# Loads in slot order, attention in tiles of 128 tokens, side work in two early pieces, and x tiles normalised ahead, in a fused retention layer

## The chip, the cores and the metric

The kernel runs on the 8 cores of one Trainium2 chip, each core on its own batch element with the same program. The metric is the device time in microseconds (us) of the slowest core, the median of several executions; lower is better.

## What is computed

Each core takes x of 2048 tokens by 1024, normalises each token, runs a retention layer of 8 heads on it (keys of 128, values of 256), and multiplies the result by a gate that is an int8-style matrix product of the same normalised x:

```python
xn = _layernorm(x)                      # (x - mean) / sqrt(var + 1e-5)
q = xn @ wq; k = xn @ wk * 128 ** -0.5; v = xn @ wv; g = xn @ wg
qr = q * cos + _rotate_every_two(q) * sin          # the same for k
qk = einsum('bhik,bhjk->bhij', qr, kr) * mask      # mask[i,j] = d_h**(i-j) / norm_i, i >= j
denom = clip(abs(qk.sum(-1)), 1.0, None)
out = einsum('bhij,bhjd->bhid', qk / denom, v)
out = out * rsqrt(mean(out * out, -1) + 1e-5)
s = (silu(g) * out.reshape(b, s, 2048)) @ wo
acc = int8(round(xn / lhs_scale)) @ int8(round(rhs / rhs_scale))   # scales: row and column maxima / 127
return x + s * silu(acc * lhs_scale * rhs_scale)
```

## The kernel before

**Slots.** The program is written out for each engine by hand, with semaphores; an engine executes its instructions in the order written. The main loop has 32 slots (`u` = 0 to 31): head `u // 4`, and a quarter of 512 tokens, `u % 4`. In a slot TensorE (PE) makes six fills (`fill(u, k)`, lines 779 and 782) of eight 128x512 matmuls each into two psP banks in turn: fills 0 and 1 are q and k with tokens on the columns, fills 2 to 5 are v and g for the four tiles of 128 tokens. Between them stands the attention of the slot before (unit `a = u - 1`). ScalarE (ACT) drains the fills: `half` copies q and k into `qk`, `value_gate` copies v into `vt` and silu(g) into `gs`.

**Attention.** It works in chunks of 256 tokens, two per slot. `scores(a, c)` makes two products into psC (256 columns, and 128 for the lower right block), VectorE (DVE) multiplies them by the decay mask (`mask`, L407) into `scb`, and PE makes `outputs(a, c)`: two tiles of 128 tokens, each of a product of q with the running state (`stb`, from the second chunk of a head on, L821) and one or two with the masked scores (L828), 257 columns each (the last is the row sum). The transposed, decayed keys (`keys`, L413) make the next state in psS (`state`, L845), which ACT copies to `stb` (L659). Three psO banks hold output tiles. For each tile ACT sums squares (`squares`, L649), DVE sets a floor (`floor`, L422), POOL adds and takes the power -1/2 (`factor`, L320 and L322, for two tiles at once), and DVE multiplies by factor and gate into `zs` (`ztile`, L431). Two slots later PE transposes them (`z_unit`) through the one psT bank, and ACT copies them to `zT` (L620).

**Rope.** SP swaps the halves of q and k by two DMAs (`sw`), and DVE makes `rope_cos` (L442) and `rope_sin` (L450, L452). scores(u, 0) wait for it in the next slot.

**The head of the kernel.** SP loads all 16 x tiles (512 KB each) into `x0` one after the other, with the cos/sin table behind four and the masks behind eight. POOL loads the weights, cast from f32 to bf16 by the DMA, `wqk` and two pieces of `wvg` for a head, double-buffered. For an x tile DVE does `stats` (L386 to L389), POOL `rstd` (L312, L314), DVE `normalise` (L394), PE eight transposes into psT, ACT a copy into `xnT` (L608). Tiles 0 to 3 stand ahead of slot 0; in slots 0 to 2 DVE runs `x_group(u + 1)`, four tiles in one piece between its ztiles and the slot's later floors, and PE transposes tile 4u+4 ahead of fill 3, 4u+5 and 4u+6 behind fills 3 and 4, and 4u+7 behind fill 5. fill(u+1, 0) waits for the last copy.

**Side work.** In slots 5 to 12 DVE takes a block of 128 rows of the transposed rhs from `xs` (`side`): largest magnitude (L466), scale, division (L472), rounding (L476); PE transposes it one slot later, behind fill 5. In slots 13 to 28 it takes an x tile's maximum and minimum (L463, L464). In slots 14 and 15 `scale_rows` spreads the rhs scales by ones-matmuls through psC.

**The end.** After slot 31 come the last attention unit among the first FFN fills (L864), then 16 token tiles of the output projection (L949) and the FFN, the gate (L593) and the sum with x on POOL (L366).

Of the kernel before, what the change touches and what calls it, by code (L numbers as in the profile page):

```python
# [30 lines left out]
def _host_tables():  # L31
# [24 lines left out]
    def by_tile(a):
# [25 lines left out]
def transposes_in_order():  # L82

    uses = [("x", i) for i in range(4)]
    for u in range(NU):
# [24 lines left out]
def build_nc():  # L110
# [144 lines left out]

    def sync(s):
        for i in range(4):
            s.dma_start(out=x0[:, i, :], in_=d_x[128 * i:128 * i + 128, :]).then_inc(s_x0[i], 16)
# [43 lines left out]

    def gpsimd(g):
# [12 lines left out]
        def factor(n):  # L316

            c = (2 * n) % 8
            g.wait_ge(s_w, 2 * n + 2)
            step(g.tensor_tensor(ycl[:, c:c + 2], wcl[:, c:c + 2], ssq[:, c:c + 2], ALU.add))  # L320
# [1 line left out]
            g.tensor_tensor(fcl[:, c:c + 2], ycl[:, c:c + 2], hlf[:, 0:2], ALU.pow).then_inc(s_f, 1)  # L322

        g.dma_start(out=wqk[0], in_=d_wqk[0].rearrange("p (c f) -> p c f", c=8)).then_inc(s_wqk[0], 16)
        for k in range(2):
            g.dma_start(out=wvg[0][:, 4 * k:4 * k + 4, :],
                        in_=d_wvg[0][:, 2048 * k:2048 * k + 2048].rearrange("p (c f) -> p c f", c=4)
                        ).then_inc((s_wvg, s_wvg2)[k][0], 16)
# [670 lines left out]
```

## Time and profile before

| | |
|---|---|
| Time, median of 3 runs (range) | 668.41 us (668.14 to 668.71) |
| The profiled execution, time | 668.17 us |
| Its span, slowest core | 666.4 us (all cores 663.1 to 666.4) |
| Instructions of that core | 11965 |
| Mean granted PE clock of the cores | 0.984 to 0.987 |

Columns of a timeline row are: start, duration, engine and line, operation, output<-inputs, count; in brackets the engine's idle time just before and what ended it. A row of the chain of waits has start, duration and what was executed or waited for; eight matmuls in a row make one piece. PEld is PE's weight load, SPq an engine's queue. PE's columns of a window are busy time and, as PEclk, the clock granted, as a share of 2.4 GHz. A matmul's listed duration is its latency; how far the next one begins is its cost.

### The profile page before, as it was taken

The page shows a single profiled execution, that of the slowest core. Times are in us where ns is not written, and L with a number is a line of the kernel's source. Part 1 is how long each engine was busy: PE and PEld are TensorE (multiplying, and loading weights), DVE is VectorE, ACT ScalarE, POOL GpSimd, SP SyncE. Part 2 cuts the span into 40 slices and gives each one's busy share as a digit, 9 for nine tenths or more (in the row PEclk, how much of TensorE's full clock was granted, in tenths as well). Part 3 has the DMA queues.
Part 4 walks back from the last instruction along what each step waited for, and adds up shares of the span by engine and source line. Part 5 has one row for each costly group of instructions (what it writes and reads, how often), then busy time and mean ns, then how long its engine had stood idle before and what let it go on. Part 6 is the DMA issues. An engine that isn't in the chain of part 4 may idle for free.

```text
span 666.4 us, 11965 instructions; the slowest of 8 cores (663.1 to 666.4 us)
## 1 busy us (share of the span) xinstructions
PE 609.3 (91%) x3568; PEld 320.5 (48%) x3568; DVE 362.9 (54%) x715; ACT 285.2 (43%) x739; POOL 165.4 (25%) x224
## 2 busy tenths in 40 slices
PE   0566769999999999999999999999989999999996
PEld 0233435555555555555555555555544444444442
DVE  4266464476667665576576576565663334343421
ACT  1242544556556655454555555555552122222210
POOL 2133241223222322122223123122212222222233
PEclk9988979999999999999999999999999999999999
DMA  8990211443253253334343343375560223232212
GB/s 187 299 284 18 48 17 32 97 109 80 62 120 106 50 111 88 88 81 92 87 108 82 84 121 80 81 156 114 84 154 32 99 93 112 94 108 83 79 48 79
DMA packets 24140, 65.74 MB, mean 99 GB/s; under 512 B 3088, under 2 KB 3344, under 8 KB 23952
## 3 DMA queue, kind: packets, MB, share of 16 engines
q1 hardware_dynamic: 18080, 47.98, 23.3%
q0 software_dynamic: 5568, 16.78, 15.2%
q8 instruction: 31, 0.51, 0.3%
q10 hardware_dynamic: 432, 0.23, 0.1%
q14 instruction: 29, 0.24, 0.1%
HBM read 64.98 MB, written 8.39 MB: 110 GB/s over the span
## 4 chain that ended last, share of the span: by engine, by line
PE 87%; DMA 4%; DVE 3%; ACT 2%; issue 2%; POOL 1%; SPq 0%; POOLq 0%; DVEq 0%; ACTq 0%
PE psP L782 32%; PE psP L779 17%; PE psO L949 17%; PE psP L864 8%; PE psT L745 6%; PE psO L828 3%; DMA zt_r<-x_tm 3%; PE psO L821 2%; PE psS L845 2%; DMA sw_r<-qk_r 1%; PE psC L794 1%; ACT xn_r L608 1%; DVE bst L386 1%; DVE bst L387 1%; ACT sqj L649 1%
## 5 line engine op out<-in xcount | busy, mean ns | idle before, releaser
L782 PE MATMUL psP<-wt_r,xn_r 128*128 128x512 bf16 x1024 | 246.9, 385 | 0.0
L782 PEld LDWEIGHTS psP<-wt_r,xn_r 128*128 128x128 bf16 x1024 | 98.6, 99 | 95.7 <-issue 5.0
L779 PE MATMUL psP<-xn_r,wt_r 128*128 128x512 bf16 x512 | 123.7, 386 | 5.4 <-ACT xn_r L608 5.4
L949 PE MATMUL psO<-xn_r,zt_r 128*128 128x512 bf16 x512 | 114.9, 379 | 0.0
L320 POOL TENSOR_TENSOR ep<-ep 128x2 f32<-128x2 f32 x64 | 30.9, 482 | 312.3 <-DVE ep L422 312.3
L641 ACT CAST vt<-psP 128x256 bf16<-128x256 f32 x128 | 47.6, 372 | 108.1 <-PE psP L782 84.7
L949 PEld LDWEIGHTS psO<-xn_r,zt_r 128*128 128x128 bf16 x512 | 49.5, 98 | 57.4
L779 PEld LDWEIGHTS psP<-xn_r,wt_r 128*128 128x128 bf16 x512 | 48.8, 99 | 58.6 <-issue 9.9
L632 ACT CAST qk_r<-psP 128x512 bf16<-128x512 f32 x64 | 37.5, 585 | 84.4 <-PE psP L779 84.4
L366 POOL TENSOR_TENSOR wt_r<-sw_r,wt_r 128x512 f32<-128x512 f32 x32 | 40.5, 1265 | 125.1 <-DVE sw_r L593 125.1
L431 DVE SCALAR_TENSOR_TENSOR zs<-psO,ep,gs 128x256 bf16<-128x256 f32 x128 | 56.0, 478 | 27.8 <-POOL ep L322 27.8
L422 DVE SCALAR_TENSOR_TENSOR ep<-psO,cols 128x1 f32<-128x1 f32 x128 | 26.2, 220 | 78.8 <-ACT sqj L649 78.7
L745 PE MATMUL psT<-idb,stg 128*128 128x128 bf16 x320 | 27.5, 236 | 40.1 <-DVE stg L394 36.8
L593 DVE TENSOR_TENSOR sw_r<-psO,cs_r 128x512 f32<-128x512 f32 x32 | 22.1, 691 | 77.2 <-PE psO L949 77.2
L322 POOL TENSOR_TENSOR ep<-ep,sm 128x2 f32<-128x2 f32 x64 | 58.4, 913 | 9.5 <-POOL ep L320 0.4
L864 PE MATMUL psP<-rq,qt 128*128 128x512 bf16 x256 | 58.3, 379 | 1.3 <-DVE qk_r L525 1.3
L407 DVE TENSOR_TENSOR scb<-psC,msk 128x384 bf16<-128x384 f32 x64 | 35.6, 556 | 43.7 <-PE psC L796 43.6
L667 ACT ACTIVATE cs_r<-qk_r,sm 128x512 bf16<-128x512 f32 x32 | 22.9, 721 | 80.1 <-DVE qk_r L525 80.1
L649 ACT ACTIVATE sqj<-psO 128x256 bf16<-128x256 f32 x128 | 49.5, 387 | 8.3 <-PE psO L828 2.4
L642 ACT ACTIVATE gs<-psP 128x256 bf16<-128x256 f32 x128 | 49.9, 390 | 0.0
L745 PEld LDWEIGHTS psT<-idb,stg 128*128 128x128 bf16 x320 | 23.2, 106 | 50.5 <-issue 45.5
L864 PEld LDWEIGHTS psP<-rq,qt 128*128 128x128 bf16 x256 | 24.8, 98 | 30.3 <-issue 1.5
(67 smaller groups left out, 634.5 us busy)
## 6 DMA issues: line engine op xcount, KB each, us to landing
zt_r<-x_tm SPq DMA_DIRECT2D x16, 512.0 KB, 21.8
wt_r<-wvg POOLq DMA_DIRECT2D x16, 512.0 KB, 6.2
sw_r<-qk_r SPq DMA_DIRECT2D x64, 128.0 KB, 2.4
xs<-x_tm SPq DMA_DIRECT2D x16, 512.0 KB, 3.8
wt_r<-x_tm SPq DMA_DIRECT2D x16, 512.0 KB, 3.9
out<-wt_r SPq DMA_DIRECT2D x32, 256.0 KB, 2.0
wt_r<-wqk POOLq DMA_DIRECT2D x8, 512.0 KB, 6.2
xs<-rhsT SPq DMA_DIRECT2D x8, 512.0 KB, 4.5
```

What stands on the lines that cost most here:

```text
L322: g.tensor_tensor(fcl[:, c:c + 2], ycl[:, c:c + 2], hlf[:, 0:2], ALU.pow).then_inc(s_f, 1)
L366: g.tensor_add(xh, gt[:, hf, :], xh).then_inc(s_fot, 1)
L431: v.scalar_tensor_tensor(zs[:, 1024 * p + 256 * i:1024 * p + 256 * i + 256], ps_o[t % 3][:, 0:256], fcl[:, t % 8:t % 8 + 1], gs[:, 1024 * ...
L632: s.copy(qk[:, u % 2, 512 * b:512 * b + 512], ps_p[b][:, 0:512]).then_inc(s_drn, 1)
L641: s.copy(vt[:, VW * (4 * p + k):VW * (4 * p + k) + 256], b[:, 0:256])
L642: s.activation(gs[:, 1024 * p + 256 * k:1024 * p + 256 * k + 256], b[:, 256:512], AF.Silu).then_inc(s_drn, 1)
L649: s.activation(sqj, ps_o[t % 3][:, 0:256], AF.Square, scale=1.0 / (16.0 * EPS ** 0.5), accum_out=ssq[:, t % 8:t % 8 + 1]).then_inc(s_sq, 1)
L745: ins = t.transpose(ps_t[:, 128 * j:128 * j + 128], src, idb)
L779: ins = t.matmul(b[:, 0:512], wqk[h % 2][:, c, 128 * k:128 * k + 128], xnT[:, tg, c, :], start=(c == 0), stop=(c == NC - 1))
L782: ins = t.matmul(b[:, 0:512], xnT[:, tg, c, 128 * (k - 2):128 * (k - 2) + 128], wvg[h % 2][:, c, :], start=(c == 0), stop=(c == NC - 1))
L864: ins = t.matmul(ps_p[hf][:, 0:512], qt[:, 1024 * (i % 2) + 128 * c:1024 * (i % 2) + 128 * c + 128], rq[:, 1024 * c + 512 * hf:1024 * c + ...
L949: ins = t.matmul(ps_o[n % 3][:, 0:512], zT[:, c, 128 * i:128 * i + 128], wo[:, c, 512 * hf:512 * hf + 512], start=(c == 0), stop=(c == 15))
```

## The change

It does the following. (1) SP loads in the order of the slots: x 0 to 3, head 0's weights in f32 into buffers that are idle at that time (`wqk_f` in `rq_r`, `wvg_f` in the place of x tiles 12 to 15), a quarter of the cos/sin table, x 4 to 7, the small tables; x 8 to 11 and the rest of the table behind slot 0's swap, x 12 to 15 behind slot 1's and behind the casts. ACT and DVE cast head 0's weights, a half each. POOL loads the other heads' as before, but head 1's in slots 1 and 2. (2) The attention works in tiles of 128 tokens: one 128-column score product, one output tile of two products, one state step and one state copy per tile, behind fills 1 to 4; masks, decay tables and the factor are per tile. (3) The side work is two pieces, the first ahead of mask 1, the second ahead of mask 2 of a slot. (4) Statistics and normalisation of tiles 4 to 15 are spread over DVE's list, up to two tiles ahead of the slot whose PE list transposes them; PE transposes 4u+4 behind fill 3, 4u+5 behind fill 4, 4u+6 and 4u+7 behind fill 5. (5) ACT loads its function table early, by a silu on one column.

```diff
     def sync(s):
-        for i in range(4):
-            s.dma_start(out=x0[:, i, :], ...).then_inc(s_x0[i], 16)
-        s.dma_start(out=cs[:, :], in_=d_cs).then_inc(s_cs, 16)
...
+        x_loads(s, 0)
+        s.dma_start(out=wqk_f, in_=d_wqk[0]).then_inc(s_wf[0], 16)
+        for k in range(2):
+            s.dma_start(out=wvg_f[:, 2048 * k:2048 * k + 2048], in_=d_wvg[0][:, 2048 * k:2048 * k + 2048]
+                        ).then_inc(s_wf[1 + k], 16)
+        s.dma_start(out=cs[:, 0:1024], in_=d_cs[:, 0:1024]).then_inc(s_cs[0], 16)
+        x_loads(s, 1)
...
+            if u == 0:
+                s.dma_start(out=cs[:, 1024:4096], in_=d_cs[:, 1024:4096]).then_inc(s_cs[1], 16)
+                x_loads(s, 2)
+            if u == 1:
+                s.wait_ge(s_cA, 2)
+                s.wait_ge(s_cD, 2)
+                x_loads(s, 3)
...
     def gpsimd(g):
...
+            if u >= 2:
+                factor(4 * u - 5)
             if u >= 1:
-                factor(2 * u - 2)
+                factor(4 * u - 4)
+                factor(4 * u - 3)
...
+            if u >= 3:
+                factor(4 * u - 2)
...
     def vector(v):
...
-        for u in range(NU + 1):
+        for u in range(1, NU + 1):
             a = u - 1
+            i = 4 * u + 6
+            mask(4 * a)
+            keys(a)
+            if a >= 1:
+                floor(4 * a - 1)
+                ztile(4 * a - 1)
+            if u == NU:
+                quantise(2)
+            side_first(u)
+            mask(4 * a + 1)
             if u < NU:
                 rope_cos(u)
+            floor(4 * a)
+            side_second(u)
...
+            mask(4 * a + 2)
+            ztile(4 * a)
+            floor(4 * a + 1)
             if u < 3:
-                x_group(u + 1)
-            side(u)
+                stats(i)
+            mask(4 * a + 3)
+            ztile(4 * a + 1)
+            if u < 3:
+                normalise(i)
+            floor(4 * a + 2)
+            if u < 3:
+                stats(i + 1)
+            if u < NU:
+                rope_sin(u)
...
+            if u < 3:
+                normalise(i + 1)
+            if u == 1:
+                stats(12)
+                stats(13)
+            ztile(4 * a + 2)
+            if u == 1:
+                normalise(12)
+                normalise(13)
...
     def scalar(s):
...
+            if a >= 0:
+                state(4 * a)
                 squares(4 * a)
+            value_gate(u, 0)
+            if a >= 0:
+                state(4 * a + 1)
                 squares(4 * a + 1)
...
+            value_gate(u, 2)
+            if a >= 0:
+                state(4 * a + 3)
+                squares(4 * a + 3)
             if u < 3:
                 x_tile(4 * u + 5)
...
             if u >= 2:
                 z_unit(u - 2)
             value_gate(u, 3)
...
     def tensor(t):
...
+        def tile_step(a, i):
+            if a >= 0:
+                outputs(a, i)
+                state(a, i)
+                if i < 3:
+                    scores(a, i + 1)
...
             fill(u, 1)
+            tile_step(a, 0)
+            fill(u, 2)
             if a >= 0:
-                outputs(a, 0)
-                state(a, 0)
-            fill(u, 2)
+                outputs(a, 1)
+                state(a, 1)
...
             if a >= 0:
-                scores(a, 1)
+                scores(a, 2)
+            fill(u, 3)
+            tile_step(a, 2)
             if u < 3:
                 x_tile(4 * u + 4)
-            fill(u, 3)
+            fill(u, 4)
+            tile_step(a, 3)
             if u < 3:
                 x_tile(4 * u + 5)
...
             fill(u, 5)
             if u < 3:
+                x_tile(4 * u + 6)
                 x_tile(4 * u + 7)
```

In the changed kernel `outputs(a, i)` makes, for tile `i` of the unit, the product of q and the state (not for a head's first tile), waits for mask `4a + i`, and makes the product with the masked scores; `state(a, i)` adds one tile's keys and values.

## Rows read from the trace of the kernel before

**Rows 1.** the page: busy us and shares; the chain by engine

```profile
PE 609.3 (91%) x3568; PEld 320.5 (48%) x3568; DVE 362.9 (54%) x715; ACT 285.2 (43%) x739; POOL 165.4 (25%) x224
...
PE 87%; DMA 4%; DVE 3%; ACT 2%; issue 2%; POOL 1%; SPq 0%; POOLq 0%; DVEq 0%; ACTq 0%
```

**Rows 2.** busy time by stretch (us, PE, PEld, DVE, ACT, POOL, PEclk, DMA, GB/s)

```profile
27.27:49.82 22.55, 17.03 (x80) 7.61 (x81) 10.93 (x19) 7.53 (x14) 5.62 (x9) 0.92 0.96 299
49.82:73.96 24.14, 16.77 (x101) 9.31 (x102) 14.98 (x30) 9.97 (x24) 8.04 (x13) 0.86 0.08 14
73.96:100.08 26.12, 17.43 (x110) 9.80 (x111) 14.98 (x30) 10.83 (x25) 8.06 (x13) 0.87 0.21 41
100.08:480.11 380.03, 377.41 (x2314) 206.13 (x2315) 239.31 (x501) 208.04 (x610) 93.13 (x137) 1.00 0.41 92
480.11:666.40 186.29, 176.65 (x933) 84.57 (x931) 71.37 (x109) 43.50 (x61) 44.07 (x37) 1.00 0.27 88
```

**Rows 3.** the chain of waits, 0 to 120 us (start, duration, what)

```profile
2.43 17.60 DMA zt_r<-x_tm
...
27.27 6.51 PE psP L779 x16
...
63.30 3.41 PE psP L782 x8
...
68.26 1.73 PE psP L782 x8
```

**Rows 4.** one stretch of plain loads alone, columns as in Rows 2

```profile
26.00:28.00 2.00, 0.75 (x3) 0.28 (x3) 0.00 (x0) 1.01 (x1) 0.00 (x0) 1.00 1.05 356
```

**Rows 5.** timeline of DVE and PE in slot 0

```profile
35.15 0.69 DVE L386 BATCH_NORM_STATS2 bst<-zt_r 128x6 f32<-128x512 f32 x1
...
39.66 0.77 PE L745 MATMUL psT<-idb,stg 128*128 128x128 bf16 x8 [4.17 <-DVE stg L394]
...
44.88 0.81 DVE L394 TENSOR_SCALAR stg<-zt_r,mv,sm 128x1024 bf16<-128x1024 f32 x1 [0.90 <-POOL sm L314]
...
47.86 0.61 PE L745 MATMUL psT<-idb,stg 128*128 128x128 bf16 x8
...
49.82 1.89 PE L779 MATMUL psP<-xn_r,wt_r 128*128 128x512 bf16 x8 [1.35 <-ACT xn_r L608]
```

**Rows 6.** the chain of waits, 95 to 140 us: what small PE pieces cost

```profile
114.87 0.11 PE psC L794
...
117.09 0.11 PE psO L828
...
123.65 0.45 PE psT L745 x8
```

**Rows 7.** timeline of DVE, POOL and PE in slots 8, 21, 22, 30, 31

```profile
173.45 1.21 DVE L466 TENSOR_REDUCE sm<-xs 128x1 f32<-128x1024 f32 x1
...
175.29 0.75 DVE L472 TENSOR_SCALAR xs<-xs,sm 128x1024 f32<-128x1024 f32 x1
...
350.10 1.15 POOL L322 TENSOR_TENSOR ep<-ep,sm 128x2 f32<-128x2 f32 x1
...
353.63 0.68 DVE L413 TENSOR_TENSOR kts<-psT,cols 128x512 bf16<-128x512 bf16 x1
...
359.41 1.21 DVE L463 TENSOR_REDUCE sm<-xs 128x1 f32<-128x1024 f32 x1
...
360.54 1.21 DVE L464 TENSOR_REDUCE sm<-xs 128x1 f32<-128x1024 f32 x1
...
458.11 0.27 PE L828 MATMUL psO<-vt,scb 128*128 128x257 bf16 x1 [0.55 <-DVE scb L407]
...
477.44 0.22 DVE L422 SCALAR_TENSOR_TENSOR ep<-psO,cols 128x1 f32<-128x1 f32 x1 [0.34 <-ACT sqj L649]
...
477.81 0.19 POOL L320 TENSOR_TENSOR ep<-ep 128x2 f32<-128x2 f32 x1 [3.15 <-DVE ep L422]
...
478.15 0.69 POOL L322 TENSOR_TENSOR ep<-ep,sm 128x2 f32<-128x2 f32 x1
```

More of the change, by code:

```diff
@@ L314, in rstd, with factor @@
             g.tensor_tensor(rsd[:, i:i + 1], rsd[:, i:i + 1], hlf[:, 0:1], ALU.pow).then_inc(s_rs, 1)
[L316 to L320, printed above, removed]
+        def factor(t):
+            c = t % 8
+            g.wait_ge(s_w, t + 1)
+            step(g.tensor_tensor(ycl[:, c:c + 1], wcl[:, c:c + 1], ssq[:, c:c + 1], ALU.add))
             g.wait_ge(s_p, npl[0])
[L322 to L328, printed above, removed]
+            g.tensor_tensor(fcl[:, c:c + 1], ycl[:, c:c + 1], hlf[:, 0:1], ALU.pow).then_inc(s_f, 1)
         g.wait_ge(s_init, 1)
@@ L453, in rope_sin, with side_tile, side_first @@
                             ALU.add).then_inc(s_rope, 1)
-        def side(u):
+        def side_tile(n):
+            return xs[:, 1024 * (n % 2):1024 * (n % 2) + 1024]
+        def side_first(u):
             n = u - R0
@@ L474, in side @@
             v.wait_ge(s_v, nv[0])
[L476 to L478 removed]
+            v.tensor_scalar(dst, xt, MAGIC, MAGIC, ALU.add, ALU.subtract).then_inc(s_side, 1)
         def diagonals(g):
@@ L581, in vector @@
                 quantise(3)
-            if a >= 0:
-                ztile(4 * a + 2)
-                ztile(4 * a + 3)
+        floor(4 * NU - 1)
+        ztile(4 * NU - 1)
         ffn_drain(2)
@@ L668, in silu @@
                              scale=ls[:, i:i + 1]).then_inc(s_g2, 1)
-        for i in range(4):
+        s.wait_ge(s_init, 2)
+        s.activation(ep[:, 32:33], hlf[:, 0:1], AF.Silu)
+        for i in range(3):
             x_tile(i)
-        s.wait_ge(s_init, 2)
+        s.wait_ge(s_wf[0], 16)
+        s.copy(wqk[0][:, 0:4, :], wqk_f[:, 0:1024].rearrange("p (c f) -> p c f", c=4)).then_inc(s_cA, 1)
+        x_tile(3)
+        s.wait_ge(s_wf[2], 16)
+        s.copy(wvg[0][:, 4:8, :], wvg_f[:, 2048:4096].rearrange("p (c f) -> p c f", c=4)
+               ).then_inc(s_cA, 1)
         for u in range(NU):
@@ L709, in scalar @@
         q_tile(1)
+        state(4 * a)
         squares(4 * a)
+        state(4 * a + 1)
         squares(4 * a + 1)
-        state(2 * a)
         z_unit(NU - 2)
         silu(0)
+        state(4 * a + 2)
+        squares(4 * a + 2)
         q_tile(2)
-        squares(4 * a + 2)
         squares(4 * a + 3)
@@ L835, in state @@
+        def state(a, i):
+            h = a // 4
+            n = 4 * a + i
             p = a % 2
-            if cc == 7:
+            ti = n % 16
+            if ti == 15:
                 return
-            if 7 * h + cc:
-                t.wait_ge(s_st, 7 * h + cc)
-            if c == 0:
+            if 15 * h + ti:
+                t.wait_ge(s_st, 15 * h + ti)
+            if i == 0:
                 t.wait_ge(s_tD, T_DVE[("k", a)])
-            for j in range(2):
-                ko = 512 * p + 128 * (2 * c + j)
-                vo = VW * (4 * p + 2 * c + j)
-                ins = t.matmul(ps_s[:, 0:257], kts[:, ko:ko + 128], vt[:, vo:vo + 257],
-                               start=(cc == 0 and j == 0), stop=(cc == 6 and j == 1),
-                               skip_group_check=True)
```

284 lines of the change are left out of this document (144 added, 140 removed).

## The prediction, made before the changed kernel was run

> **What bounds the kernel now.** I read the page first: TensorE (PE) is busy for 91% of the span and carries 87% of the chain that ended last; no other engine has over 54% [rows 1]. Then busy time and clock by stage [rows 2]: from 100 us on PE is busy all the time at full clock (377.4 of 380.0 us in slots 3 to 31). The holes are ahead of that: nothing is projected before 27.27 us, and slots 0, 1 and 2 take 22.6, 24.1 and 26.1 us against about 12.8 for a later one. So two questions decide: what the new head costs, and whether the late slots, which only PE bounds now, stay so.
>
> The chain of waits of the head [rows 3] shows the first: 17.6 us wait for x tiles 0 to 3, whose loads share the DMA engines with all of x and with head 0's weights. The first 16 projections run at half speed (6.51 us for 16, against 1.73 us for eight later). In each of slots 0 to 2 PE stands for 4 to 6 us while VectorE (DVE) does statistics and normalisation, and the next fill takes 3.4 us, half speed, the lower clock of 1.2 GHz; the clock granted over these slots is 0.86 to 0.92 [rows 2].
>
> **The change, part 1: loads in order of need.** Ahead of the first fill SP now loads x 0 to 3 (2.1 MB) and head 0's q/k weights in f32 (1.05 MB), then v/g (2.1 MB) and the second quarter of x. Plain loads moved 356 GB/s [rows 4], so an x tile takes 1.5 us. Estimates: x 0 lands at 5.5 us, x 3 at 10, q/k at 13, v/g by 19.5, x 4 to 7 at 22 to 26. Then DVE leads: its group of four tiles ran 10.5 us from the first statistics to the end of the last normalisation (35.15 to 45.69) [rows 5], so x 3 is normalised at 16.0. ScalarE (ACT) copies x 2, casts half of the q/k weights (about 1.0 us, sized like its 1024-column copies) and copies x 3: first fill at 19.0 instead of 27.27, **-8.3 us**. Bounds: 16.5 if the cast hides, 24 if the loads run at 200 GB/s. The other casts (about 1.9 us on ACT, 2.3 on DVE) lie beside the first two fills; without that cover they cost at most 4. POOL loses three cast loads ahead of its first rstd and issues head 1's in slots 1 and 2, behind rstd steps; slot 4 needs them, some 20 us on. SP's new wait for the casts in slot 1 holds back x 12 to 15 and the swaps behind it, but the casts are done in slot 0: nothing. The swap DMAs of slot 0 no longer stand behind eight x tiles, but x 8 to 11 stand behind them.
>
> **Part 2: slots 0 to 2.** Statistics and normalisation run up to two tiles ahead, so the 4 to 6 us pauses ahead of fill 3 go. What is late next: tiles 4u+6 and 4u+7 both come behind the last fill, with one psT buffer: transposes 0.45 [rows 6], ACT's drain of the last fill (about 0.6) and copy (1.0), transposes 0.6, copy 1.0 and four handoffs: 3.9 us in which nothing is projected, against 1.96 now (47.86 to 49.82) [rows 5]. Slot 0: two fills at half clock 6.5, four at 1.73 are 6.9, two transposed tiles 0.9, end 3.9: 18.2. Slot 1: six fills 10.4, attention 1.75, two tiles 0.9, end 4.5 (tile 11 is normalised 0.6 late, behind rope): 17.6. Slot 2: 10.4 + 1.75 + 0.9, z transposes 0.45 and 2.0 of waiting for ACT's copy of tile 13, 0.4 for a mask behind the statistics, end 3.9: 19.8. Sum 55.6 against 72.8: **-17.2 us** (bounds -10 and -19). Slot 3 starts at 74.6 instead of 100.08.
>
> **Part 3: PE columns.** A 257-column matmul costs 0.11 us, scores 0.11 for 256 columns; 128 columns cost 0.056 (eight transposes in 0.45) [rows 6]. Outputs: 304 matmuls become 248 (per head and slot pair of 256 tokens, 2 x 1 + 3 products become 2 x 2). States: 112 become 120. Scores: 64 of 256 and 64 of 128 columns become 128 of 128. So 48 x 0.11 + (64 x 0.167 - 128 x 0.056) = 8.8 us over the kernel, 0.27 per slot; slots 3 to 31 hold 29 of the 32 units: **-7.8 us**. An ordinary slot becomes 12.58, before stalls.
>
> **Part 4: DVE's order.** This gives back. Take zero at a slot's first fill. Scores 0 follow at 1.73, mask 0 starts at 2.06 (0.2 long), keys at 2.28; keys took 0.60 to the next instruction [rows 7]. Then come floor(4a-1) and, right behind it, ztile(4a-1), which needs POOL's factor of that very floor. Floor 0.22, handoff 0.15, POOL 0.19, gap 0.15, POOL 0.69, handoff 0.1 [rows 7]; with one column for two the pow is perhaps 0.1 shorter. So 1.4 us in which DVE waits: ztile at 4.3, free at 4.7. Now side_first, 1.13 from one reduction to the next [rows 7], and only then mask(4a+1), at 5.8. Queued behind: rope, the floor, the second side piece, masks 2 and 3. PE wants mask 1 at 5.96 (fills 0 to 2 and attention, its first output product done); it has it at 5.8 + 0.29 + 0.15 (the end of a mask to PE, 457.96 to 458.11) [rows 7] = 6.24. Stall 0.27 in the 16 slots with an x tile, and 0.07 at mask 2 behind the second reduction: 16 x 0.34 = 5.4.
>
> The 8 slots with a block of rhs do more: their first piece is the reduction and two small steps, 1.84 from the reduction at 173.45 to what follows at 175.29 [rows 7], of which the last handoff falls away: 1.70 for 1.13, so mask 1 is 0.84 late; the second piece (0.75, the rounding 0.69 and a handoff) makes mask 2 late by 0.40. And state 3 and squares 3 now stand on ACT ahead of the z copy (0.29 + 0.38): the copy ends 0.2 after fill 5, and the rhs transposes wait for that. 8 x 1.44 = 11.5. Slots 3, 4 and 29 to 31 have no side piece: mask 1 at 4.7 is early. Together **+16.9 us**. From below: 0, if the pieces fit under a fill. From above: POOL's factor at the 1.15 us of a busy DVE [rows 7] and 0.51 for the sum adds 0.9 per slot in 24 slots. I take the idle-DVE rows, since DVE stands idle just then.
>
> PE's other new waits have cover: states must be copied within one fill (1.73), and ACT has them copied 0.8 early or more; POOL's eight small steps per slot instead of four are some 5 of 12.6 us. If ACT were a microsecond later, each tile step would stall by the 0.2 that is left.
>
> **Part 5: tail.** 186.3 us from the last fill [rows 2], all but 20 unchanged. One unit saves 0.27; tile steps interleave with the FFN fills, and DVE's order there trades one wait for another: **-0.3** (bounds -2, +2). The scale rows of slots 14 and 15 (about 2 us each) stay.
>
> Sum: -8.3 - 17.2 - 7.8 + 16.9 - 0.3 = -16.7. The profiled execution took 668.17 (span 666.4 and 1.8 around it), 0.24 under the median of 668.41. 668.17 - 16.7 = **651.5**, or 651.7 against the median; the difference is below what I can size.
>
> **Rivals.**
> (a) The side pieces hide: POOL's factor is quicker, or mask 1 comes in time. For it: DVE is busy only 54%. Against it: the order is fixed and the factor cannot begin before its floor. Then part 4 is 0: 634.6.
> (b) The clock falls at the slot ends of slots 0 to 2. For it: a pause of 4.17 us ahead of 39.66 [rows 5] was followed by a fill at half speed, as the one in [rows 3], and the new one is 3.9 us with only transposes in it. Against it: pauses of 1.35 with transposes around them were followed by 1.73. Three fills at 3.41 for 1.73 [rows 3]: +5.0, 656.5. The Trainium skill, "TensorE: Matmul & The Clock Gate", section "Loop structure matters more than you think", says that pauses between matmul bursts, set by the loop nest, let the array go cold; by that rule this rival is the result, and the rows so far agree for the longer pauses alone.
> (c) The change doesn't do what it says of the loads: the 16 engines are full either way, f32 weights bring more bytes in, and x 4 to 7 land late. At 200 GB/s the first fill is at 24 and slot 0 loses 3 more: 659.5. Against it: 356 GB/s in plain loads.
> (d) Slower: POOL's factor runs at its slow rows (0.51 and 1.15), though DVE waits. Place: floor(4a-1) to ztile(4a-1) in the 24 side slots. Price: 0.9 x 24 = 21, giving 672.6. It decides once that stretch is over 2.2 us for 1.4: 18.2 us over 24 slots are 0.76 each. The slow rows had DVE running two-input operations beside them, which speaks against it.
>
> **How the numbers follow.** Forecast 0.47, its own range 645 to 656 (tail and cast bounds). (a) 0.18, (b) 0.20, (c) 0.09, (d) 0.06. The range 636 to 663 takes in the forecast, (b), most of (c) and the part of (a) where some stall is left; outside are the rest of (a), (d) and a bad (c), under 0.2 together. A difference under 0.2% (1.3 us) can't be told from none: only where (c) and (d) come half, 0.03. Slower 0.06; faster 0.91.
>
> **What would show it.** Part 1: the first fill near 19 us. Part 2: slots 0 to 2 at 18, 18, 20 us, no pause ahead of fill 3, and two waits of PE for ACT's x copies at each slot's end. Part 3: 128-column scores only, 248 output matmuls, 12.5 us in slots 3 and 4. Part 4: in slots 5 to 28 PE waits for the mask under the second output, about 0.3 us with x tiles and 0.8 with rhs blocks, and DVE waits for POOL behind the first floor; x slots near 12.9, rhs slots near 14.5. Wrong if mask waits are missing (a), if eight matmuls take 3.4 us after a slot's end (b), if DVE waits for x tiles after 20 us (c), if POOL's pow takes over 1 us behind the first floor (d).

## The result: 660.2 us, half of the gain that was forecast

The changed kernel takes 660.16 us (median; 659.88 to 661.11) where the kernel before takes 668.45 on the same chip: ratio 0.9875, interval 0.9862 to 0.9889, or -8.3 us. The forecast was -16.7 in the profiled execution and 651.5 us. The time is inside the range and on the side that was named, but half of the gain is missing. The profiled execution took 659.88 us; its slowest core is core 7. In some executions the cores of one die, or two of them, show a lower granted clock and take longer; the ratios below leave these out, and as the profiled execution of e8_poolw was one, on cores 0 and 1 (0.953 and 0.942), its row in the table is of cores 2 to 7. The page of the changed kernel, busy time and the chain by engine (answers to [rows 1]):

```profile
PE 610.9 (93%) x3520; PEld 312.1 (47%) x3520; DVE 358.1 (54%) x773; ACT 300.7 (46%) x806; POOL 196.3 (30%) x349
...
PE 82%; DVE 5%; issue 4%; DMA 3%; POOL 2%; ACT 2%; SPq 1%; POOLq 0%; DVEq 0%; ACTq 0%
```

Busy time by stage: slots 0, 1, 2, slots 3 to 31, and the rest; columns as in [rows 2], whose rows these answer:

```profile
21.12:41.39 20.27, 15.34 (x80) 7.19 (x81) 13.17 (x24) 9.66 (x15) 5.25 (x10) 0.95 0.93 291
41.39:62.00 20.61, 16.88 (x100) 9.02 (x101) 13.96 (x30) 10.12 (x26) 6.56 (x15) 0.83 0.37 118
62.00:83.40 21.40, 17.02 (x108) 9.30 (x109) 12.77 (x29) 11.14 (x27) 9.15 (x18) 0.90 0.32 57
83.40:474.54 391.14, 381.29 (x2270) 198.90 (x2271) 235.02 (x553) 219.33 (x668) 125.44 (x253) 1.00 0.41 91
474.54:658.00 183.46, 176.34 (x931) 84.54 (x931) 70.29 (x111) 43.96 (x63) 45.32 (x43) 1.00 0.28 90
```

The stages give the whole difference, step by step:

| step of the forecast | forecast, us | slowest core after, less [rows 2] |
|---|---|---|
| 1: first fill | -8.3 | 21.12 - 27.27 = -6.2 |
| 2: slots 0 to 2 | -17.2 | 62.3 - 72.8 = -10.5 |
| 3 and 4: slots 3 to 31 | -7.8 + 16.9 = +9.1 | 391.1 - 380.0 = +11.1 |
| 5: rest | -0.3 | 183.5 - 186.3 = -2.8 |
| sum | -16.7 | -8.4 |

Three views show where the missing 8 us are. First, PE at the ends of slots 0 and 1 (start, duration, what, and in brackets the idle time before it and what ended that):

```profile
33.91 1.89 PE L878 MATMUL psP<-wt_r,xn_r 128*128 128x512 bf16 x8
37.01 0.61 PE L833 MATMUL psT<-idb,stg 128*128 128x128 bf16 x8 [1.21 <-DVE stg L427]
39.13 1.01 PE L833 MATMUL psT<-idb,stg 128*128 128x128 bf16 x8 [1.51 <-DVE stg L427]
41.39 3.57 PE L875 MATMUL psP<-xn_r,wt_r 128*128 128x512 bf16 x8 [1.25 <-ACT xn_r L683]
...
54.82 1.89 PE L878 MATMUL psP<-wt_r,xn_r 128*128 128x512 bf16 x8
56.65 0.61 PE L833 MATMUL psT<-idb,stg 128*128 128x128 bf16 x8
59.73 1.01 PE L833 MATMUL psT<-idb,stg 128*128 128x128 bf16 x8 [2.48 <-DVE stg L427]
62.00 3.57 PE L875 MATMUL psP<-xn_r,wt_r 128*128 128x512 bf16 x8 [1.25 <-ACT xn_r L683]
```

Between the last fill and the next PE does two transposed tiles in some 5.5 us, and the next eight matmuls are listed at 3.57 us where eight before the pause are listed at 1.89; from start to start that is 3.37 (41.39 to 44.76) for 1.73. The granted clock from 41.39 to 44.9 is 0.50, the lower level of 1.2 GHz. Rival (b) has come in. Second, DVE's waits in the head (same columns):

```profile
7.17 0.69 DVE L419 BATCH_NORM_STATS2 bst<-zt_r 128x6 f32<-128x512 f32 x1 [3.21 <-DMA zt_r<-x_tm]
9.54 0.69 DVE L419 BATCH_NORM_STATS2 bst<-zt_r 128x6 f32<-128x512 f32 x1 [0.77 <-DMA zt_r<-x_tm]
...
26.78 0.69 DVE L419 BATCH_NORM_STATS2 bst<-zt_r 128x6 f32<-128x512 f32 x1 [6.00 <-DMA zt_r<-x_tm]
```

On this core x 0 is there at 7.17 us, not 5.5, and x 4 at 26.78, not 22. Third, an ordinary slot with an x tile, DVE, POOL and PE together:

```profile
349.32 0.18 POOL L349 TENSOR_TENSOR ep<-ep 128x1 f32<-128x1 f32 x1 [3.58 <-DVE ep L455]
349.65 0.56 POOL L351 TENSOR_TENSOR ep<-ep,sm 128x1 f32<-128x1 f32 x1
...
350.31 0.48 DVE L464 SCALAR_TENSOR_TENSOR zs<-psO,ep,gs 128x256 bf16<-128x256 f32 x1 [1.14 <-POOL ep L351]
...
350.71 1.21 DVE L498 TENSOR_REDUCE sm<-xs 128x1 f32<-128x1024 f32 x1
...
351.84 0.28 DVE L440 TENSOR_TENSOR scb<-psC,msk 128x128 bf16<-128x128 f32 x1
351.91 0.27 PE L911 MATMUL psO<-stb,qkr 128*128 128x257 bf16 x1
...
352.26 0.27 PE L915 MATMUL psO<-vt,scb 128*128 128x257 bf16 x1
```

DVE stands 1.14 us for POOL's factor of the floor just done, does the z step and the reduction, and only then mask 1 (351.84); PE's second product (352.26) follows the end of that mask. This slot takes 12.92 us, as forecast (12.9).

### The profile page after: what moved, and what is told of

Same layout as the page of the kernel before. It is cut to its first block, busy times and chain, and to the rows that moved or that the text cites. A ratio compares the mean times of both kernels' runs of the same rounds, so it can differ in the third digit from the quotient of the medians.

```text
span 658.0 us, 12635 instructions; the slowest of 8 cores (652.3 to 658.0 us)
## 1 busy us (share of the span) xinstructions
PE 610.9 (93%) x3520; PEld 312.1 (47%) x3520; DVE 358.1 (54%) x773; ACT 300.7 (46%) x806; POOL 196.3 (30%) x349
## 3 DMA queue, kind: packets, MB, share of 16 engines
q0 software_dynamic: 5136, 15.21, 14.2%
## 4 chain that ended last, share of the span: by engine, by line
PE 82%; DVE 5%; issue 4%; DMA 3%; POOL 2%; ACT 2%; SPq 1%; POOLq 0%; DVEq 0%; ACTq 0%
PE psP L878 29%; PE psO L1040 17%; PE psP L875 15%; PE psP L956 8%; PE psT L833 5%; DMA zt_r<-x_tm 3%; PE psO L915 3%; PE psS L931 2%; PE psO L911 2%; DVE sm L500 1%; PE psC L890 1%; POOL ep L351 1%; ACT xn_r L683 1%; DVE scb L440 1%; DVE bst L419 1%
## 5 line engine op out<-in xcount | busy, mean ns | idle before, releaser
L878 PE MATMUL psP<-wt_r,xn_r 128*128 128x512 bf16 x1024 | 241.6, 379 | 0.1
L878 PEld LDWEIGHTS psP<-wt_r,xn_r 128*128 128x128 bf16 x1024 | 93.8, 97 | 93.4 <-issue 0.3
L349 POOL TENSOR_TENSOR ep<-ep 128x1 f32<-128x1 f32 x128 | 35.7, 279 | 268.6 <-DVE ep L455 268.6
L464 DVE SCALAR_TENSOR_TENSOR zs<-psO,ep,gs 128x256 bf16<-128x256 f32 x128 | 61.7, 482 | 69.0 <-POOL ep L351 68.4
L351 POOL TENSOR_TENSOR ep<-ep,sm 128x1 f32<-128x1 f32 x128 | 86.3, 674 | 18.5 <-POOL ep L349 0.4
L440 DVE TENSOR_TENSOR scb<-psC,msk 128x128 bf16<-128x128 f32 x128 | 36.8, 287 | 86.8 <-PE psC L890 86.7
L956 PE MATMUL psP<-rq_r,qt 128*128 128x512 bf16 x256 | 58.4, 379 | 0.0
L734 ACT ACTIVATE stb<-psS 128x257 bf16<-128x257 f32 x120 | 47.6, 397 | 5.0 <-PE psS L931 5.0
L915 PE MATMUL psO<-vt,scb 128*128 128x257 bf16 x128 | 34.8, 272 | 7.9 <-DVE scb L440 6.4
L956 PEld LDWEIGHTS psP<-rq_r,qt 128*128 128x128 bf16 x256 | 24.8, 98 | 28.8
```

The costliest lines, as they stand in the source:

```text
L351: g.tensor_tensor(fcl[:, c:c + 1], ycl[:, c:c + 1], hlf[:, 0:1], ALU.pow).then_inc(s_f, 1)
L464: v.scalar_tensor_tensor(zs[:, 1024 * p + 256 * i:1024 * p + 256 * i + 256], ps_o[t % 3][:, 0:256], fcl[:, t % 8:t % 8 + 1], gs[:, 1024 * ...
L734: s.activation(stb[:, VW * (m % 2):VW * (m % 2) + 257], ps_s[:, 0:257], AF.Copy, scale=float(D_H[h] ** (128.0 * (i + 1) - 1024.0))).then_i ...
L878: ins = t.matmul(b[:, 0:512], xnT[:, tg, c, 128 * (k - 2):128 * (k - 2) + 128], wvg[h % 2][:, c, :], start=(c == 0), stop=(c == NC - 1))
L915: t.matmul(o, scb[:, 128 * (n % 2):128 * (n % 2) + 128], vt[:, vo:vo + 257], start=(ti == 0), stop=True).then_inc(s_oF, 1)
L956: ins = t.matmul(ps_p[hf][:, 0:512], qt[:, 1024 * (i % 2) + 128 * c:1024 * (i % 2) + 128 * c + 128], rq[:, 1024 * c + 512 * hf:1024 * c + ...
```

## The experiments

All are edits of the changed kernel; times are ratios to the kernel before, run beside them, and a difference of 0.0015 is 1 us. "Slots" are spans from the first fill of one slot to that of the next in the timeline of PE, median of the eight cores:

| kernel | ratio (interval) | first fill at | slot 0 | slot 1 | slot 2 | slot 3 | slots 4 to 30 |
|---|---|---|---|---|---|---|---|
| changed | 0.9875 (0.9862-0.9889) | 20.7 | 18.9 | 20.2 | 21.3 | 14.2 | 364.2 |
| e1_warm | 0.9822 (0.9809-0.9835) | 20.3 | 18.4 | 18.6 | 19.6 | 12.6 | 364.9 |
| e11_warm_wo | 0.9799 (0.9786-0.9812) | 20.2 | 18.4 | 18.8 | 19.6 | 12.6 | 363.9 |
| e3_xearly | 0.9830 (0.9816-0.9844) | 20.3 | 18.9 | 19.7 | 19.5 | 12.6 | 364.2 |
| e2_swap | 0.9619 (0.9602-0.9636) | 19.7 | 18.6 | 20.0 | 21.3 | 14.3 | 347.5 |
| e4_pool | 1.0006 (0.9997-1.0016) | 19.4 | 18.8 | 20.1 | 21.4 | 14.3 | 372.4 |
| e5_light | 0.9853 (0.9837-0.9869) | 19.6 | 16.8 | 20.0 | 21.3 | 14.3 | 364.1 |
| e8_poolw (cores 2 to 7) | 0.9942 (0.9924-0.9960) | 25.4 | 17.3 | 19.4 | 21.4 | 14.1 | 364.1 |
| e6_swap_xearly | 0.9572 (0.9559-0.9585) | 19.6 | 19.2 | 19.6 | 19.6 | 12.6 | 347.3 |
| e7_swap_xearly_warm | 0.9548 (0.9535-0.9561) | 20.2 | 18.6 | 18.7 | 19.1 | 12.6 | 347.2 |
| e9_order | 0.9562 (0.9548-0.9575) | 20.4 | 18.9 | 19.3 | 19.1 | 12.6 | 347.5 |
| e10_warm0 | 0.9561 (0.9547-0.9574) | 19.2 | 22.3 | 18.0 | 19.1 | 12.6 | 348.1 |
| e12_best_wo | 0.9520 (0.9508-0.9532) | 20.2 | 19.1 | 18.6 | 19.1 | 12.6 | 347.1 |

Each span is from one execution. Nine of these kernels have the same program up to the first fill (the changed one, e1, e11, e3, e2, e4, e6, e7 and e12), and their first fills lie at 19.4 to 20.7 us, so a difference of up to 1.3 us in that column is scatter.

**The clock at the slot ends: extra matmuls in the pause.**

```diff
+        def warm(u, k):
+            t.wait_ge(s_drn, 6 * u + 5)
+            for c in range(k):
+                t.matmul(ps_p[0][:, 0:512], wqk[0][:, c, 0:128], xnT[:, u, c, :],
+                         start=(c == 0), stop=(c == k - 1))
...
                 x_tile(4 * u + 6)
+                warm(u, 6)
                 x_tile(4 * u + 7)
+                warm(u, 4)
```

> The changed kernel with ten extra matmuls of 512 columns in each pause at the end of slots 0 to 2 (six between the transposes of x tiles 4u+6 and 4u+7, four behind the latter; their result is overwritten by the next fill). In the changed kernel fill 0 of slots 1, 2 and 3 took 3.57, 3.57 and 3.47 us for its eight matmuls where a fill at the full clock takes 1.73. Theory 1 (the pause lowers the clock to 1.2 GHz, nothing else makes these fills slow): the three fills take 1.73 us again, 3 x 1.8 = 5.4 us less in all, about 654.8 us, and the pause itself stays as long as it was. Rival (the fills are slow for another reason, their weights or their data come late, or the clock falls through these matmuls too): fill 0 stays at 3.5 us and the time is the changed kernel's, 660.2, or up to 1 us more where the extra matmuls push the last transposes back.

0.9822: 3.5 us less than the changed kernel. PE at the end of slot 0 (core 1):

```profile
35.23 1.46 PE L885 MATMUL psP<-xn_r,wt_r 128*128 128x512 bf16 x6
36.91 0.61 PE L833 MATMUL psT<-idb,stg 128*128 128x128 bf16 x8 [0.22 <-DVE stg L427]
37.35 1.03 PE L885 MATMUL psP<-xn_r,wt_r 128*128 128x512 bf16 x4
38.76 1.89 PE L875 MATMUL psP<-xn_r,wt_r 128*128 128x512 bf16 x8 [0.39 <-ACT xn_r L683]
```

More work on PE, and the kernel is faster. No fill 0 of slots 1 to 3 is slow any more, on any core, and slots 1, 2 and 3 are 1.6 us shorter each: 4.9 together (the 1.8 a fill that was expected set a listed 3.57 against 1.73 from start to start). The end shows only 3.5 of it; where the rest went is in e11_warm_wo.

**What took part of it back: the output weights' load.** In e1_warm the slowest core lost 2.4 us in slot 30 (15.02 for 12.57), where DVE stands for the swapped halves of q and k:

```profile
443.36 0.69 DVE L483 TENSOR_TENSOR sw_r<-sw_r,cs_r 128x1024 bf16<-128x1024 bf16 x1 [4.22 <-DMA sw_r<-qk_r]
```

The edit moves the 1 MB loads of slots 29 to 31 behind the slot's first two factors on POOL:

```diff
-            if u >= 29:
-                k = u - 29
-                g.wait_ge(s_fill, 6 * u)
...
+            if u == NU:
+                wo_load(u)
...
                 factor(4 * u - 4)
                 factor(4 * u - 3)
+            if 29 <= u < NU:
+                wo_load(u)
```

> As e1_warm, with the loads of the output weights (1 MB each, GpSimd's queue) of slots 29 to 31 issued in the middle of the slot, behind the factors of its first two tiles, instead of at its start. In e1_warm, whose fills 0 of slots 1 to 3 were at the full clock, the slowest core lost some 2.2 us again in slot 30 (15.02 us for 12.5): VectorE waited 4.22 us for the halves of q and k swapped by DMA, while the 1 MB load was under way, and four of the eight cores show over 3 us there. Theory 1 (the swap is late because the 1 MB load starts at the same time; this took back part of what the clock gave): VectorE's wait falls under 1.5 us, slots 4 to 30 take 364.1 on every core, 1.3 to 2.2 us less than e1_warm: ratio 0.979 to 0.980. Rival 1 (the load of x for the output, 1.5 MB on SP's queue from slot 28, is what is in the way): the wait of 3 to 4 us stays, ratio 0.982. Rival 2 (the later load meets the next slot's swap): the wait moves to slots 31 and 32, ratio 0.982.

0.9799, another 1.5 us less (0.3 to 2.7 by the two intervals). No core waits for a swap in these slots now, and slots 4 to 30 take 363.9 to 364.0 on all eight. The same step of DVE on core 1 follows its predecessor at once:

```profile
440.35 0.68 DVE L487 TENSOR_TENSOR sw_r<-sw_r,cs_r 128x1024 bf16<-128x1024 bf16 x1
```

With this the clock's price reaches the end: 0.9875 - 0.9799 = 0.0076, 5.1 us, rival (b)'s +5.0. The later load was not run without the extra matmuls; slot 30 of the changed kernel takes 12.57 us on its slowest core and at most 13.08 on the others, so alone it had little to give there.

**The pause itself: x tiles one fill earlier in slots 1 and 2.**

```diff
             if a >= 0:
                 scores(a, 2)
+            if 1 <= u < 3:
+                x_tile(4 * u + 4)
             fill(u, 3)
...
-                x_tile(4 * u + 4)
+                x_tile(4 * u + 4 + (u > 0))
...
             fill(u, 5)
+            if u == 0:
+                x_tile(6)
             if u < 3:
-                x_tile(4 * u + 6)
                 x_tile(4 * u + 7)
```

> The changed kernel with the x tiles of slots 1 and 2 transposed one fill earlier (4u+4, 4u+5, 4u+6 behind fills 2, 3, 4; only 4u+7 at the slot's end); slot 0 is as it was. Theory 1 (two staged tiles at the slot's end make the pause of 5.5 us, of which one tile is about 1.9, and the pause makes the next fill slow): slots 1 and 2 are 1.9 us shorter each, and where the shorter pause keeps the clock, 1.8 each besides; about -4 to -7 us, 653 to 656. Rival 1 (the x tiles are not there earlier: VectorE normalises them late, so TensorE stands for them behind fills 2 to 4 instead): within 1.5 us of 660.2. Rival 2 (the pause stays over what the clock bears): -3 us and fill 0 still at 3.5.

0.9830, 3.0 us less: under theory 1's 4 to 7, at rival 2's number. Slots 2 and 3 gain 1.8 and 1.7, slot 1 only 0.5. The end of slot 2 (core 6) has one tile and one short pause, and the fill behind it, of which one record is missing, is at full clock:

```profile
78.30 0.61 PE L840 MATMUL psT<-idb,stg 128*128 128x128 bf16 x8
80.40 1.67 PE L882 MATMUL psP<-xn_r,wt_r 128*128 128x512 bf16 x7 [1.49 <-ACT xn_r L687]
```

Slot 3's gain is the clock: its fill 0 is at full speed on all cores. Behind slot 1 the fill is still slow, at least in part, on every core but core 7, as rival 2 had it, and with one tile less at its end slot 1 gained little: PE waits 2.03 us for DVE ahead of the last tile there (core 7). In slot 2 the shorter pause did give something: 18.57 us on core 7, with fill 0 at full clock and one tile at its end, against 19.62 in e1_warm, at full clock with two. That is 1.05, not 1.9.

**DVE's order: the z step behind the first side piece.**

```diff
             if a >= 1:
                 floor(4 * a - 1)
-                ztile(4 * a - 1)
             if u == NU:
                 quantise(2)
             side_first(u)
+            if a >= 1:
+                ztile(4 * a - 1)
             mask(4 * a + 1)
```

> The changed kernel with one edit of VectorE's order: the z step of the last tile of the slot before (t = 4a-1) stands behind the side work's first piece instead of ahead of it. In the changed kernel VectorE waits 1.14 us for GpSimd's factor there (x slots), with mask 1 behind it. Theory 1 (the slots with side work are longer because this wait pushes mask 1 back, and TensorE stands for mask 1): the 16 slots with x work go from 12.91 to about 12.57 us and the 8 with rhs work from 14.1-14.5 to about 13.0, together -5 to -15 us: about 650 us. Rival (VectorE has too much to do between mask 0 and mask 1 whatever it waits for, or the z step done later makes the evacuation of z late in its place): within 2 us of 660.2.

0.9619: 17.1 us less, from three lines. The same place of a slot as above (core 5):

```profile
333.18 1.21 DVE L498 TENSOR_REDUCE sm<-xs 128x1 f32<-128x1024 f32 x1
333.42 0.18 POOL L349 TENSOR_TENSOR ep<-ep 128x1 f32<-128x1 f32 x1 [3.59 <-DVE ep L455]
333.74 0.56 POOL L351 TENSOR_TENSOR ep<-ep,sm 128x1 f32<-128x1 f32 x1
...
334.40 0.48 DVE L464 SCALAR_TENSOR_TENSOR zs<-psO,ep,gs 128x256 bf16<-128x256 f32 x1
334.80 0.28 DVE L440 TENSOR_TENSOR scb<-psC,msk 128x128 bf16<-128x128 f32 x1
...
336.12 0.27 PE L916 MATMUL psO<-vt,scb 128*128 128x257 bf16 x1
```

The reduction lies over POOL's factor, the z step waits for nothing, mask 1 begins 2.59 us behind mask 0 (332.21) and not 3.72 (351.84 less 348.12), and PE waits for no mask in slots 5 to 28. Slots with x take 12.46 to 12.58 (12.8 to 13.3, mostly 12.91), apart from 13 to 15, which also have rhs transposes or scale rows; those with rhs take 12.7 to 13.3 (14.0 to 14.6). By the medians of the cores the 16 slots with x lose 6.9 us together and the 8 with rhs 9.9.

**The same wait, made longer.** One addition more in POOL's factor of each unit's last tile:

```diff
             g.wait_ge(s_w, t + 1)
+            if t % 4 == 3:
+                step(g.tensor_tensor(ycl[:, c:c + 1], wcl[:, c:c + 1], ssq[:, c:c + 1], ALU.add))
+                g.wait_ge(s_p, npl[0])
             step(g.tensor_tensor(ycl[:, c:c + 1], wcl[:, c:c + 1], ssq[:, c:c + 1], ALU.add))
```

> The changed kernel with one instruction more on GpSimd: the addition ahead of the factor of each unit's last tile is done twice (its shorter rows take 0.18 to 0.19 us, its longer ones about 0.5). Theory 1 (VectorE's z step of that tile waits for this factor with mask 1 behind it, so GpSimd's chain is on the path of every slot with side work): 0.2 to 0.5 us in each of these 24 slots, 5 to 12 us more than the changed kernel's 660.2. Rival (the factor is done when VectorE comes to the z step, and it is the length of the z step itself, done ahead of mask 1, that counts): within 1 us of 660.2.

1.0006 (0.9997 to 1.0016), 8.8 us more: slots with x mostly take 13.25 (+0.33), those with rhs 14.3 to 14.9 (+0.33), slots 4 and 29, without side work, 12.46 as before. 24 x 0.33 = 7.9. The added row is 0.19 long and starts 0.32 behind the first, so its length and its handoff reach PE whole (POOL, core 3):

```profile
355.35 0.18 POOL L350 TENSOR_TENSOR ep<-ep 128x1 f32<-128x1 f32 x1 [3.58 <-DVE ep L458]
355.67 0.19 POOL L352 TENSOR_TENSOR ep<-ep 128x1 f32<-128x1 f32 x1
356.00 0.56 POOL L354 TENSOR_TENSOR ep<-ep,sm 128x1 f32<-128x1 f32 x1
```

**The loads at the start: undo them, lighten them, reorder them.** e8_poolw gives head 0's weights back to POOL's converting transfers; the two v/g loads and the four casts go like the line shown:

```diff
-        s.dma_start(out=wqk_f, in_=d_wqk[0]).then_inc(s_wf[0], 16)
...
+        head_wqk(g, 0)
+        head_wvg(g, 0, 0)
+        head_wvg(g, 0, 1)
```

> The changed kernel with part 1 undone for head 0's weights: they are loaded and converted by GpSimd's three transfers as in the kernel before, beside the x tiles, and the f32 loads on SP's queue and the four conversions are gone; the order of the other loads is the changed one. Theory 1 (the first fill was late in the kernel before because these transfers share the DMA engines with the first x tiles, and the f32 loads behind them are what brings it forward): the first fill goes from 19-21 us back to 25-27, and of these 6 us most reach the end: 664 to 667. Rival 1 (x tiles 4 to 7 are there earlier, as they no longer stand behind the weights, and slots 0 and 1 take 2 to 3 us back): 662 to 663. Rival 2 (the slot order of the other loads alone made the first fill earlier): 660, with the first fill at 19 to 21.

0.9942: these loads are worth 0.0067, 4.5 us (3 to 6 by the intervals): theory 1's end, though slots 0 and 1 take back 1.6 and 0.8 of the 4.7 by which the first fill moves (25.4), as rival 1 had it. By the medians of the table only 2.3 us are left at slot 4. The median core of the executions behind the ratio takes 659.2 to 659.5 us, that of the changed kernel's 655.2 to 656.8, which lies between; all of it is far from 8.3. e5_light leaves out 1 MB:

```diff
-        for k in range(2):
...
+        s.dma_start(out=wvg_f[:, 0:2048], in_=d_wvg[0][:, 0:2048]).then_inc(s_wf[1], 16)
```

> The changed kernel without the load of the second half of head 0's v/g weights (1 MB); the first half is converted in its place, so that the v and g of head 0 are computed with half of their weights replaced. Theory 1 (at the start the loads set the pace: the first slots are late because x tiles 4 to 7 stand behind these weights in the queue): 1 MB at about 300 GB/s is 3.5 us, so x tiles 4 to 7 land some 3.5 us earlier, VectorE's wait of 6.0 us ahead of tile 4 shrinks by as much, and slot 0 loses its lateness of 2 us and slot 1 some 1 us: -2 to -3 us, about 657.5. Rival (slots 0 and 1 are long because of VectorE's own work on the x tiles, not of their landing): under 0.7 us.

0.9853, 1.5 us less: slot 0 loses 2.1 us and slot 1 nothing, and DVE's wait for x 4 on core 7 falls from 6.00 to 0.71, so slot 0 does wait for the landing of x 4 to 7. The two intervals overlap (0.9862 to 0.9869): the place is shown, the size at the end is not sharp. e9_order puts x 4 and 5 ahead of the second half of the weights, on top of e7_swap_xearly_warm below:

```diff
         for k in range(2):
...
+            if k == 1:
+                s.dma_start(out=cs[:, 0:1024], in_=d_cs[:, 0:1024]).then_inc(s_cs[0], 16)
+            for i in range(4 + 2 * k, 6 + 2 * k):
+                s.dma_start(out=x0[:, i, :], in_=d_x[128 * i:128 * i + 128, :]).then_inc(s_x0[i], 16)
-        s.dma_start(out=cs[:, 0:1024], in_=d_cs[:, 0:1024]).then_inc(s_cs[0], 16)
-        x_loads(s, 1)
```

> As e7_swap_xearly_warm, with the loads at the start in another order: x tiles 4 and 5 stand in SP's queue ahead of the second half of head 0's v/g weights (1 MB) and the first piece of the cos/sin table, not behind them. Nothing is left out. In e7 x tile 4 landed at 24.56 us and VectorE idled 4.15 us for it, and from there its chain over tiles 4 to 7 runs to the end of slot 0 (12.3 us to the transposes of tile 7). Theory 1 (the landing of x tiles 4 and 5 behind these weights is what makes slot 0 19 us long in place of 17): VectorE's wait shrinks by 2.5 to 3.5 us and slot 0 by 1.5 to 3: ratio 0.951 to 0.9525, 635.5 to 637 on the scale of the 668.4 of the kernel before, against 638.2 for e7. Rival (the second half of the weights becomes late in its place, and fill 2 of slot 0 stands for it, or the loads of a pair of cores share a rate so that tiles 4 and 5 only trade places with it): the same as e7 within 0.7 us.

0.9562 against 0.9548: nothing gained. DVE has x 4 at 20.57, but now ACT stands 4.32 us for the second half of the weights, and the evacuations of q and k are behind it in its queue (core 3, timeline of all engines up to 29 us):

```profile
20.57 0.69 DVE L425 BATCH_NORM_STATS2 bst<-zt_r 128x6 f32<-128x512 f32 x1 [0.18 <-DMA zt_r<-x_tm]
...
25.12 1.90 ACT L761 CAST wt_r<-zt_r 128x2048 bf16<-128x2048 f32 x1 [4.32 <-DMA zt_r<-wvg]
26.93 1.07 ACT L714 CAST qk_r<-psP 128x512 bf16<-128x512 f32 x2
...
27.87 1.46 PE L888 MATMUL psP<-wt_r,xn_r 128*128 128x512 bf16 x6 [0.75 <-ACT qk_r L714]
```

e10_warm0 adds, to e9_order, three matmuls behind each transposed tile ahead of the first fill:

```diff
+        t.wait_ge(s_init, 2)
         for i in range(4):
             x_tile(i)
+            for c in range(3):
+                t.matmul(ps_p[0][:, 0:512], idb, vt[:, 0:512], start=(c == 0), stop=(c == 2))
```

> As e9_order, with three extra matmuls of 512 columns (identity times the v buffer, overwritten later) behind the transposes of each of x tiles 0 to 3, ahead of the first fill. In e7 the first two fills took 5.05 us for sixteen matmuls, in the changed kernel's slowest core over 6, where sixteen take 3.6 at the full clock. Theory 1 (the clock is at 1.2 GHz there because TensorE did only transposes before it, and nothing later hides that): 1.4 to 2.5 us less than e9_order. Rival (VectorE's chain over x tiles 4 to 7, which starts at the landing of tile 4, sets the end of slot 0, so faster first fills only wait longer there): the first two fills in 3.6 us, slot 0 ends where it did, the time within 0.7 us of e9_order's.

0.9561: the rival's time, but not its way. The first two fills take 3.6 us and start 1.2 earlier (which is within the scatter); PE then stands 4.26 us for ACT (core 6), and the next two fills are slow in their place (6.44 us, granted clock 0.55):

```profile
19.46 3.61 PE L885 MATMUL psP<-xn_r,wt_r 128*128 128x512 bf16 x15 [0.60 <-ACT xn_r L690]
27.33 6.44 PE L888 MATMUL psP<-wt_r,xn_r 128*128 128x512 bf16 x16 [4.26 <-ACT qk_r L714]
```

Slot 0 therefore ends later, 22.3 us long for 18.9, and slot 1 is 1.3 shorter. The slow pair of fills was moved, not removed, so what the clock alone is worth in the head isn't shown. Of the edits of the head, taking bytes away shortened slot 0; another order and warm first fills only moved the waits.

**Together.** e6_swap_xearly joins e2_swap and e3_xearly, e7_swap_xearly_warm adds the extra matmuls (as in e1_warm in slot 0, four ahead of and four behind the last x tile in slots 1 and 2), e12_best_wo the later output weights; they have no other edits.

> The edits of e2_swap and e3_xearly together: the z step of the last tile of the slot before stands behind the first side piece, and the x tiles of slots 1 and 2 are transposed one fill earlier. The two touch different slots, so their gains should add: ratio to the kernel before 0.9619 - (0.9875 - 0.983) = 0.957, about 640 us. Rival (they meet in slots 1 and 2, where the moved z step and the earlier x tiles both want VectorE between masks 1 and 3): no better than e2_swap, 643.

0.9572 (0.9559 to 0.9585), as the sum had it.

> As e6_swap_xearly, with the extra matmuls of e1_warm in the pauses (six and four at the end of slot 0, four and four at the ends of slots 1 and 2, where only one x tile is left there). Theory 1 (what is left at the slot ends after e6 is the clock at the end of slots 0 and 1): fill 0 of slots 1 and 2 at 1.7 to 1.9 us, 1.5 to 3 us less than e6_swap_xearly: about 638. Rival (the pauses are too short by then for the clock to fall, and the extra matmuls now push the last transpose back): the same as e6 or up to 1 us more.

0.9548: 1.6 us less, theory 1; fill 0 of slots 1 and 2 is at full clock on all cores. The extra matmuls cost something where they aren't needed: slot 2 takes 19.1 us, and 18.57 on the two cores of e6_swap_xearly whose fill 0 of slot 2 is at full clock without them.

> As e7_swap_xearly_warm, with the same edit of the output weights' loads as in e11_warm_wo. In e7 the cores that end slot 0 late show no wait in slots 28 to 31 (347.1 us for slots 4 to 30), the others 348.0 to 348.6. Theory 1 (as for e11): 347.1 on every core, and 0 to 1 us less than e7, ratio 0.9535 to 0.9548. Rival (as for e11): 0.955.

0.9520: 1.9 us less than e7_swap_xearly_warm (0.7 to 3.1 by the two intervals), and 347.1 us for slots 4 to 30 on every core: theory 1 by the trace, its 0 to 1 us a little small. By the ratio this is 636.3 us on the scale of 668.4: 24 us under the changed kernel, and 32 under the kernel before.

## Why the prediction was half right

**Part 4 and part 3 held.** Slots with x came out mostly at 12.91 (12.9), with rhs at 14.0 to 14.6 (14.5), without side work at 12.46 to 12.57 (12.58; 29/32 of 8.8 is 8.0, not 7.8), and the two rows that carried the argument, a wait of DVE for POOL behind the first floor and a PE wait under the second output, are there. The mechanism was priced at +16.9; taking it away gave -17.1, and lengthening it gave what was added. That the sum fits so closely is partly luck: the slots with x were worth 6.9 for 5.4, those with rhs 9.9 for 11.5. Rival (a), that the side pieces hide, and (d), a slow POOL, are out: POOL's pow took 0.56 behind the first floor.

**Part 2 failed at one assumption:** that a pause of 3.9 us with two transposed tiles in it keeps the clock, and fill 0 of slots 1 to 3 takes 1.73. On the slowest core it takes 3.37. That was rival (b), held at 0.20, with its place and its price (+5.0; 4.9 in the slots of e1_warm, 5.1 at the end of e11_warm_wo). The sum should have had it: [rows 5] had a pause of 4.17 with a slow fill behind it, and 1.35 was the only pause shown to be harmless; 3.9 is nearer to the first. The Trainium skill, "TensorE: Matmul & The Clock Gate", section "Loop structure matters more than you think", says that the loop nest determines whether matmuls stay warm, and shows a long wait for a DMA between matmuls as what makes PE cold. The trace agrees, though the waits here are for DVE and ACT: a fill listed at 3.57 us behind the pause, and at 1.89 with matmuls in it. And the pause was longer than 3.9: 5.5 us, because tile 4u+7 came late from DVE (1.5 and 2.5 us of waiting, and 1.2 for tile 4u+6 in slot 0), which the step had at 0 for slot 0 and 0.6 for slot 1. With a warm clock slot 1 is still 18.6, not 17.6; slot 2 is 19.6, as forecast (19.8).

**Part 1 failed at the load rate and at what follows from it.** 356 GB/s was read from a stretch in the middle of the head [rows 4]; on core 7 of the changed kernel the loads move 203 GB/s from 2 to 7 us and 307 to 322 from 12 to 27, x 0 lands 1.7 us late, and the first fill is at 21.1, where 19.0 was forecast. Not every core is late: on cores 0, 4 and 6 DVE has x 0 at 4.9 to 5.1 us and the first fill comes at 18.9 to 19.3, as forecast; on the others x 0 comes at 5.6 to 7.5 and the first fill at 20.6 to 21.1. Why they differ stays open, and the slowest core counts. Slot 0 then waits for x 4 on every core (22.95 to 26.78). This is rival (c), at a third to a half of its 8 us. The step also booked the whole 8.3 us as gain; e8_poolw shows 1.6 and 0.8 of the first fill's move given back in slots 0 and 1, because x 4 to 7 stand behind the weights.

**Part 5** was too small: -2.8 for -0.3, a little over its bound. Before, a wait of 1.31 for DVE stood ahead of the third FFN fill; in the changed tail the fills run on with a tile step between each two. No run isolates it.

The shortfall of the slowest core adds up: first fill 2.1, slots 0 to 2 6.7 (3.3 of it fill 0 of slots 1 and 2 at 3.37 for 1.73, 2.1 slot 0, 1.3 the rest of slot 1), slot 3's cold fill and the like 2.0, less 2.5 of the tail: 8.3.

## What to carry to other kernels

An engine in order that waits for another engine's answer to its own last step should be given the independent work first: three lines moved in DVE's order were worth twice the whole change. A pause of some 4 to 5.5 us that holds only transposes is to be priced with a slow fill behind it until a row shows otherwise, and matmuls of no use can be cheaper than the pause. A gain at the head is worth what is left of it after the next thing that waits for the same loads, and a gain anywhere shifts later transfers: look where they then meet.

## What the runs showed of the hardware that was not expected

The eight cores' first fills lie 2.2 us apart (18.9 to 21.1) with the same program. In the changed kernel's profiled execution one core of each pair 0/1, 2/3, 4/5 and 6/7 has its first x tile 1.4 to 2.6 us before the other (4.97 and 6.53, 5.57 and 7.00, 4.86 and 7.47, 5.13 and 7.17). The swap of 128 KB halves, 2.3 us from issue to landing over the changed kernel, took 7.2 to 8.7 in slot 30 of the slowest core of e1_warm, where a 1 MB converting load had been issued 4 us before it, and 2.2 to 2.4 in e11_warm_wo, where that load was issued half a slot later.
